# Attention's last two steps written out by themselves, and the experts' parameters made inside attention

## What was changed

Five things are done together.

- `steps` runs 24 bodies. What the bodies 24 and 25 did is written out for each engine, in another order, together with the routing of groups 8 to 10 and the rows of group 11; GpSimd's scatters are split around its inverse roots and exponentials, and some normalising and ranking goes from GpSimd to VectorE.
- `attention_over` waits for other events: the last group's rows, the last-but-one's logits and inverse root.
- The parameters are made by `raw_clamps` (ScalarE) and `make_parameters` (VectorE) in step 1 of attention, into tensors that live through both phases.
- The experts' second weights arrive with their bias and zeroes as one padded array, so that one transfer takes the place of two and of a memset on VectorE.
- `EARLY` goes from 7 to 6: one more shared group (six in place of five) is done inside the block loop.

```diff
     def attention_over(self, eng):
-        eng.wait_ge(self.s_ranks, self.NG - 2)
-        eng.wait_ge(self.s_hg, self.NG)
-        eng.wait_ge(self.s_carry, 2 * (self.NG - 2) + 1)
-        eng.wait_ge(self.s_mine, self.NG - 2)
+        eng.wait_ge(self.s_t1, self.NG)
+        eng.wait_ge(self.s_kept, self.NG)
+        eng.wait_ge(self.s_logit, self.NG - 1)
+        eng.wait_ge(self.s_rstd, self.NG - 1)
+
+    def raw_clamps(self, act):
+        act.wait_ge(self.s_par, self.PARAMETERS)
+        a.activation(self.raw_abs[:, :, :], self.par[:, 3:5, :], ACT.Abs).then_inc(self.s_raw, 1)
+        ...
+        a.activation(self.raw_exp[:, :, :], self.raw_abs[:, :, :], ACT.Exp, scale=-1.0).then_inc(self.s_raw, 1)
+        ...
+        a.activation(self.raw_abs[:, :, :], self.raw_exp[:, :, :], ACT.Ln, bias=1.0).then_inc(self.s_raw, 1)
+
+    def make_parameters(self, dve):
+        v.memset(self.sact[FI:FI + 1, :], 1.0)
+        dve.wait_ge(self.s_par, self.PARAMETERS)
+        ...
+        v.tensor_scalar(self.sw2[0:FI, :], self.sw2[0:FI, :], prm[:, self.SCALE, E1:E1 + 1], None, ALU.mult).then_inc(s_prm, 1)
...
-            for g in range(NSTEP + 2):
+            for g in range(NSTEP):
                 body(g, g % 2)
...
 # TensorE
             steps(pe, body)
+            end, s = NSTEP - 1, (NSTEP - 1) % 2
+            turn(end, 1)
+            r.rows(pe, r.NG - 2, p_t)
+            r.route(pe, r.NG - 3, p_p[0])
+            apply(end, s, 1)
+            ln2.to_columns(pe, end - 1)
+            output(end)
+            ln2.to_rows(pe, end)
+            r.prefix(pe, r.NG - 3, p_p[1])
+            ln2.to_columns(pe, end)
+            r.columns(pe, r.NG - 2, p_t)
+            pe.wait_ge(r.s_logit, r.NG - 2)
+            r.route(pe, r.NG - 2, p_p[0])
+            r.rows(pe, r.NG - 1, p_t)
...
 # ScalarE, in body
+                if g == 1:
+                    r.raw_clamps(act)
...
 # GpSimd
             steps(pool, body)
+            r.send(pool, r.NG - 4, range(0, 3))
+            r.exp_gap(pool, r.NG - 3)
+            r.send(pool, r.NG - 4, range(3, 5))
+            ln2.inverse_root(pool, NSTEP - 1)
+            r.send(pool, r.NG - 4, range(5, 6))
+            r.inverse_root(pool, r.NG - 2)
+            r.send(pool, r.NG - 4, range(6, 2 * GB))
...
 # VectorE, in body
+                if g == 1:
+                    r.make_parameters(dve)
...
             steps(dve, body)
+            end = NSTEP - 1
+            r.places(dve, r.NG - 4)
+            r.shares(dve, r.NG - 4)
+            negative_mean(ln2, 1, end - 1)
+            r.read_logits(dve, r.NG - 3, p_p[0])
+            r.choose(dve, r.NG - 3)
+            store_h(end - 1)
+            residual(end, end % 2)
+            r.masks(dve, r.NG - 3)
+            r.hots_before(dve, v, r.NG - 3)
+            ln2.statistics(dve, end)
+            r.statistics(dve, r.NG - 2)
+            negative_mean(ln2, 1, end)
+            r.read_prefix(dve, r.NG - 3, p_p[1])
+            r.ranks(dve, v, r.NG - 3)
+            r.normalise(dve, v, r.NG - 2)
+            r.number_rows(dve, v, r.NG - 2)
+            store_h(end)
+            r.places(dve, r.NG - 3)
+            r.shares(dve, r.NG - 3)
+            r.read_logits(dve, r.NG - 2, p_p[0])
...
 # second mixture
-        EARLY, PACE = 7, 18
+        EARLY, PACE = 6, 18
...
             r.attention_over(sp)
             sp.dma_start(blob[:, :, 0:DN], w["eW1"]).then_inc(s_w, 16)
-            sp.dma_start(blob[0:FI, :, DN:PR], w["eW2"]).then_inc(s_w, 16)
-            sp.wait_ge(s_set, SET)
-            sp.dma_start(blob[FI:HIDR, :, DN:PR], w["eb2"]).then_inc(s_b2in, 16)
+            sp.dma_start(blob[:, :, DN:WROW], w["eW2"]).then_inc(s_w, 16)
...
 # GpSimd
-            r.send(pool, NG - 3, range(0, 3))
+            r.send(pool, NG - 3, range(0, GB))
             r.inverse_root(pool, NG - 1)
             r.exp_gap(pool, NG - 2)
-            r.send(pool, NG - 3, range(3, 2 * GB))
-            r.send(pool, NG - 2, range(0, GB))
+            r.send(pool, NG - 3, range(GB, 2 * GB))
+            r.send(pool, NG - 2, range(0, 6))
             r.exp_gap(pool, NG - 1)
-            r.send(pool, NG - 2, range(GB, 2 * GB))
+            r.send(pool, NG - 2, range(6, 2 * GB))
             r.send(pool, NG - 1)
```

More of the change, by code:

```diff
@@ L1544, in __init__ @@
         self.number = sb("number", [MAXB, 1 + PERE])
+        self.prm = sb("prm", [FI, 8, E1 + 1])
+        self.tiny = sb("tiny", [FI, E1 + 1])
+        self.inv = sb("inv", [FI, E1 + 1])
+        self.raw_abs = sb("raw_abs", [FI, 2, E1 + 1])
+        self.raw_exp = sb("raw_exp", [FI, 2, E1 + 1])
+        self.raw_pos = sb("raw_pos", [FI, 2, E1 + 1])
+        self.clamp = sb("clamp", [FI, 2, E1 + 1])
+        self.sact = sb("sact", [FI + 1, N])
         self.pos = [sb(f"pos{i}", [ROWS, 2 * GB], U32) for i in range(RX)]
@@ L1548, in __init__ @@
             sem("const"), sem("set"), sem("hg"), sem("to_rows"), sem("rows_kept"))
-        self.s_par = sem("parameters_in")
+        self.s_par, self.s_raw, self.s_prm = sem("parameters_in"), sem("clamps_raw"), sem("parameters_made")
         self.s_stats, self.s_mv, self.s_var, self.s_rstd, self.s_xn, self.s_dup, self.s_ids = (
@@ L1557, in __init__ @@
             sem("posf"), sem("pos"), sem("odds"), sem("total"), sem("first_share"), sem("share"))
-    CONST, SET, PARAMETERS = 16 * 5, 8, 16 * 5
+    CONST, SET, PARAMETERS, MADE = 16 * 5, 8, 16 * 5, 7
+    SMALLEST = 2.0 ** -40
+    HIG, LOG, HIU, LOU, SLOPE, SLOPEB, LIFT, SCALE = range(8)
     def load(self, sp, w):
@@ L1569, in attention_over @@
     def attention_over(self, eng):
-        eng.wait_ge(self.s_ranks, self.NG - 2)
-        eng.wait_ge(self.s_hg, self.NG)
-        eng.wait_ge(self.s_carry, 2 * (self.NG - 2) + 1)
-        eng.wait_ge(self.s_mine, self.NG - 2)
+        eng.wait_ge(self.s_t1, self.NG)
[3 more added lines that the diff above has]
+    def raw_clamps(self, act):
+        a = self.nc.scalar
+        act.wait_ge(self.s_par, self.PARAMETERS)
+        a.activation(self.raw_abs[:, :, :], self.par[:, 3:5, :], ACT.Abs).then_inc(self.s_raw, 1)
+        act.wait_ge(self.s_raw, 1)
+        a.activation(self.raw_exp[:, :, :], self.raw_abs[:, :, :], ACT.Exp, scale=-1.0).then_inc(self.s_raw, 1)
+        act.wait_ge(self.s_raw, 2)
+        a.activation(self.raw_abs[:, :, :], self.raw_exp[:, :, :], ACT.Ln, bias=1.0).then_inc(self.s_raw, 1)
@@ new lines, in make_parameters @@
+    def make_parameters(self, dve):
+        v, par, b1, prm, tiny, s_prm = self.nc.vector, self.par, self.b1, self.prm, self.tiny, self.s_prm
+        v.memset(self.sact[FI:FI + 1, :], 1.0)
+        dve.wait_ge(self.s_par, self.PARAMETERS)
+        v.tensor_scalar(self.raw_pos[:, :, :], par[:, 3:5, :], 0.0, None, ALU.max)
+        v.scalar_tensor_tensor(tiny[:, :], par[:, 0, :], -1.0, par[:, 0, :], ALU.mult, ALU.max).then_inc(s_prm, 1)
+        v.tensor_tensor(prm[:, self.LIFT, :], b1[:, 1, :], par[:, 2, :], ALU.add)
+        dve.wait_ge(s_prm, 1)
+        v.tensor_scalar(tiny[:, :], tiny[:, :], self.SMALLEST, self.SMALLEST, ALU.is_lt, ALU.mult).then_inc(s_prm, 1)
+        dve.wait_ge(s_prm, 2)
+        v.tensor_tensor(prm[:, self.SLOPE, :], par[:, 0, :], tiny[:, :], ALU.add).then_inc(s_prm, 1)
+        dve.wait_ge(s_prm, 3)
+        v.reciprocal(self.inv[:, :], prm[:, self.SLOPE, :]).then_inc(s_prm, 1)
+        v.tensor_tensor(prm[:, self.SLOPEB, :], prm[:, self.SLOPE, :], b1[:, 0, :], ALU.mult)
+        dve.wait_ge(s_prm, 4)
+        v.tensor_tensor(prm[:, self.SCALE, :], par[:, 1, :], self.inv[:, :], ALU.mult)
+        dve.wait_ge(self.s_raw, 3)
+        v.tensor_tensor(self.clamp[:, :, :], self.raw_pos[:, :, :], self.raw_abs[:, :, :], ALU.add).then_inc(s_prm, 1)
+        dve.wait_ge(s_prm, 5)
+        v.tensor_tensor(prm[:, self.HIG:self.LOU:2, :], self.clamp[:, :, :], b1[:, :, :], ALU.subtract)
+        v.scalar_tensor_tensor(prm[:, self.LOG:self.SLOPE:2, :], self.clamp[:, :, :], -1.0, b1[:, :, :], ALU.mult, ALU.subtract)\
+            .then_inc(s_prm, 1)
+        dve.wait_ge(s_prm, 6)
+        v.tensor_scalar(self.sw2[0:FI, :], self.sw2[0:FI, :], prm[:, self.SCALE, E1:E1 + 1], None, ALU.mult).then_inc(s_prm, 1)
@@ L2177, in _ @@
             steps(act, body)
+            end = NSTEP - 1
+            probs_out(end, 1)
+            normalise(ln2, 1, end - 1)
+            r.keep_rows(act, r.NG - 2, p_t)
+            vec_out(end, 1)
+            scale_y(end - 1)
+            normalise(ln2, 1, end)
+            scale_y(end)
+            r.copy_x(act, r.NG - 2, p_t)
+            act.wait_ge(s_h, NSTEP)
+            r.copy_in(act, r.NG - 1)
+            r.repeat_rows(act, nc.scalar.copy, r.NG - 2)
+            r.keep_rows(act, r.NG - 1, p_t)
         @block.gpsimd
@@ L2383, in sem @@
             return signals[-1]
-        SMALLEST = 2.0 ** -40
         UP, DN, PR, WROW = FI, 2 * FI, 2 * FI + 128, 2 * FI + 128 + 8
-        HIG, LOG, HIU, LOU, SLOPE, SLOPEB, LIFT, SCALE = range(8)
```

(43 more changed lines are left out.)

## The program it belongs to

```python
# attention: 64 positions attend to one another at each of 95 steps, 8 heads of 64
q, k, v = h @ Wq, *split(h @ Wkv)
prob = softmax(max(-scale/2 * sqdist(q, k), -1.5 * scale * sqdist(q, k - mu)))
x = h + (prob @ v) @ Wo
h = layernorm(x)
# second mixture: each token goes to 2 of 16 experts, and all go to a shared expert
def swiglu5(h, alpha, gate_scale, up_shift, gate_clamp_raw, up_clamp_raw):
    g = clip(h[..., ::2], -softplus(gate_clamp_raw), softplus(gate_clamp_raw))
    u = clip(h[..., 1::2], -softplus(up_clamp_raw), softplus(up_clamp_raw))
    return g * sigmoid(g * alpha) * gate_scale * (u + up_shift)
...
w, idx = top_k(softmax(layernorm(h) @ gate_w + gate_b), 2)     # routing
```

## Baseline

| what | value |
|---|---|
| time, median of 3 runs | 2163.69 us (2162.25 to 2166.55) |
| profiled execution, its own time | 2154.22 us |
| its span in the profile | 2151.3 us |
| TensorE busy in the span | 1903.1 us (88%) |
| VectorE / ScalarE / GpSimd busy | 71% / 57% / 45% |
| mean granted TensorE clock | 0.945 of full speed |

### One profiled run, no edit

How to read it: one execution, slowest core, us unless ns; L and a number is a source line. 1 busy time by engine, 2 the same in 40 slices (tenths; PEclk the granted TensorE clock), 3 DMA queues, 4 the chain that set the end, 5 groups by cost and what they waited for, 6 DMA issues and landing times. The chain is left out here.

```text
span 2151.3 us, 46210 instructions
## 1 busy us (share of the span) xinstructions
PE 1903.1 (88%) x16314; PEld 1323.0 (61%) x16314; DVE 1527.7 (71%) x3461; ACT 1230.3 (57%) x2203; POOL 966.0 (45%) x870
## 2 busy tenths in 40 slices
PE   5889999799997999999999997999988889677772
PEld 4768888655554566666666654666665666456662
DVE  4533555668877999999999984776776667665555
ACT  2443444555554677767777775776666566335551
POOL 0000000035444888888888882013434433645552
PEclk9999999999999999999999999999999999698896
DMA  7975554589800000000000000000000000256565
GB/s 271 330 266 171 164 152 136 162 352 413 355 2 11 11 10 10 10 10 10 10 10 10 10 11 29 2 2 12 12 11 16 18 12 12 65 165 163 164 169 191
DMA packets 129742, 211.86 MB, mean 98 GB/s; under 512 B 28051, under 2 KB 97348, under 8 KB 120204
## 3 DMA queue, kind: packets, MB, share of 16 engines
q1 hardware_dynamic: 121004, 193.48, 26.8%
q0 software_dynamic: 6624, 12.70, 1.7%
q10 hardware_dynamic: 1920, 3.11, 0.4%
HBM read 98.97 MB, written 111.44 MB: 98 GB/s over the span
## 5 line engine op out<-in xcount | busy, mean ns | idle before, releaser
L1274 POOL TENSOR_TENSOR b_pool_c<-b_pool_b 128x512 f32<-128x512 f32 x384 | 492.3, 1291 | 109.4 <-ACT b_pool_b L1201 62.3
L1201 ACT ACTIVATE b_pool_b<-b_pool_a,c_b 128x1024 f32<-128x1024 f32 x384 | 436.6, 1150 | 176.7 <-DVE b_pool_a L1437 160.0
L1437 DVE TENSOR_TENSOR b_pool_a<-b_p_s,c_shares 128x1024 f32<-128x1024 f32 x384 | 454.3, 1215 | 52.3 <-PE b_p_s L1040 47.3
L1038 PE MATMUL b_p_s<-c_x_hi,c_w_hi 128*128 128x512 f32 x384 | 294.8, 768 | 6.0 <-DVE b_pool_a L1437 6.0
L1045 PE MATMUL b_p_y<-b_pool_c,c_w 128*128 128x512 f32 x384 | 195.8, 591 | 0.0
L1045 PE MATMUL b_p_p<-b_pool_c,c_w 128*128 128x512 f32 x384 | 194.8, 591 | 0.0
L1215 POOL MEMSET b_ln_power<- 96x4 f32 x1 | 0.1, 97 | 412.9 <-POOLq L67 412.9
L701 POOL TENSOR_TENSOR d_ln_rstd<-d_ln_var,d_ln_power 128x2 f32<-128x2 f32 x48 | 33.8, 705 | 308.8 <-DVE d_ln_var L697 308.8
L2690 POOL DMA_INDIRECT e_again<-e_by,e_xb x111 | 108.8, 980 | 108.0 <-ACT e_by L2667 70.6
L1326 DVE TENSOR_TENSOR b_pool_b<-b_p_s,b_decay 96x384 f32<-96x384 f32 x256 | 124.6, 546 | 39.8 <-PE b_p_s L909 39.6
L1039 PE MATMUL b_p_s<-c_x_lo,c_w_hi 128*128 128x512 f32 x384 | 152.7, 398 | 0.0
(11 more groups left out here) (352 smaller groups left out, 4543.8 us busy)
## 6 DMA issues: line engine op xcount, KB each, us to landing
slots<-b_pool_c SPq DMA_DIRECT2D x55, 1040.0 KB, 25.3
e_wb<-e_weights SPq DMA_DIRECT2D x111, 164.0 KB
band_scratch<-a_work SPq DMA_DIRECT2D x16, 1024.0 KB, 5.4
a_work<-z_scratch SPq DMA_DIRECT2D x64, 256.0 KB, 3.3
a_work<-band_scratch SPq DMA_DIRECT2D x16, 1023.5 KB, 7.8
z_scratch<-a_work SPq DMA_DIRECT2D x56, 256.0 KB, 2.3
a_raw<-in_Wc SPq DMA_DIRECT2D x16, 512.0 KB, 6.1
e_xb<-slots SPq DMA_DIRECT2D x111, 65.0 KB
```

What stands on the lines that cost most here:

```text
L1038: nc.tensor.matmul(p_h[q % SLOTS][:, 0:WIDE], w1_hi[:, q, :], x_hi[s][:, :], start=True, stop=False)
L1201: nc.scalar.activation(hid[q % SLOTS][:, :, :], gelu_in[q % SLOTS][:, :, :], ACT.Gelu, bias=b1[:, q:q + 1]).then_inc(s_ge, 1)
L1274: nc.gpsimd.tensor_tensor(both[q % SLOTS][:, :], hid[q % SLOTS][:, 0, :], hid[q % SLOTS][:, 1, :], ALU.add).then_inc(s_bo, 1)
L1437: v.tensor_tensor(gelu_in[q % SLOTS][:, :, :], p_h[q % SLOTS][:, 0:WIDE].unsqueeze(1).to_broadcast([128, 2, WIDE]), shares[s][:, :, :], AL ...
```

## A guess before measuring

No engine is full; a chain through six queues from the last attention step to the first expert block bounds the stretch. Gaining 9 to 10 us less about 2 us in step 1 nets about 8: 2155.5 us, range 2148 to 2163.

## Timing with the edit

New time over old: 0.9964, so close to no change.

The changed kernel takes 2156.6 us, the kernel before timed beside it 2166.1 us (17 runs of each): the ratio is 0.9964, with a 95% interval from 0.9951 to 0.9977, or 7.8 us (5 to 11) less by that ratio; the two medians lie 9.5 us apart. That is faster, by 0.4%. Timed once more, beside the experiments, it was 0.9978 (0.9956 to 0.9999), or 4.7 us.

The account below looks back on a forecast made before the run.

Parts of the forecast that it names:

- The sum: From the drain to the first expert block: 9 to 10 us gained, about 2 us lost in attention step 1, net about 8.
- The split of the scatters around the inverse roots: Attention's drain: GpSimd's inverse root stands behind eight scatters, so the first normalisation after the last output waits 10.49 us.
- 3 to 4 us of work taken off GpSimd: GpSimd's queue after attention: the change takes 3 to 4 us of normalising and ranking off it.
- The fetches about 10 us ahead: Scatters before the loop: 41 us of scatters, 5 us of powers and a few waiting; slot fetches move about 10 us ahead.
- The loop about 12 us ahead, and one shared group of 3.5 us back into it: Block loop: starts about 12 us earlier, with one of seven shared groups, about 3.5 us, pushed into it.
- The parameters in attention step 1 cost about 2 us: Attention step 1: it now holds two table loads of 1.28 us and the parameters, costing about 2 us.
- Two rows were read loosely: Profile readings: TensorE two thirds busy in the block loop; some 5 us of parameters on VectorE after 1.87 us of memset.
- The way to the other side that was named: Loop gives back the early start, extra group costs in full, step 1 stalls 5 us or clock drops: about 2168 us; slower 0.13.

## Afterwards

### Why the prediction was right about the time, and where its sum was not

The forecast was a gain of 8 us; the measured one is 7.8 us (0.9964, 0.9951 to 0.9977), and 4.7 us in a second timing. The main cause of the outcome is the rewritten drain. With only that drain, its barrier and the padded array of weights, the parameters still made behind the barrier and seven early shared groups, the ratio is 0.9982 (0.9967 to 0.9997), or 3.9 us, half of the gain; with six early groups as well it is 0.9946 (0.9926 to 0.9966). The parameters made in attention, with the padded array, gave 0.9987 (0.9971 to 1.0002) and the six early groups alone 1.0003 (0.9989 to 1.0016), which can't be told from nothing. The padded array did not run alone.

What the drain changes can be read in the traces. Normalising, ranking and copying of routed rows goes from GpSimd to VectorE and ScalarE, so that GpSimd is busy for 38.4 to 39.1 us from the first to the last of the 32 scatters in the seven traces with the new drain, and for 43.2 to 44.3 us in the four with the old. In three traces of the change the table of blocks, behind which VectorE does most of the shared groups that precede the loop, is ready 52.4, 53.6 and 55.5 us behind the last attention exponential, against 56.5 and 56.8 us in two of the kernel before. No run puts this work alone back on GpSimd, so that it makes the gain is read from the traces and not shown.

The sum came out right in part by luck: it took the loads of the blocks' rows, which wait for all scatters, to be a bound of the loop's start, 10 us earlier. They moved by about 5 us, and they do not bound it. In all eleven traces TensorE goes from the last early shared group into the first block without a pause, 10.5 to 19.1 us after the first load of rows was issued.

Point by point:

- *The split of the scatters around the inverse roots would bring the last normalisation, and with it the last group's rows, forward.* This step failed, and with it the reading under it, that the normalisation waits 10.49 us because the inverse root stands behind eight scatters. In the kernel before the statistics were ready 13.8 us behind the last exponential and the root began at 15.1, so the scatters cost it 1.3 us; after its end VectorE's queue held the normalisation for another 1.9 us. The wait ahead of the normalisation fell to 7.85 us, but the rows of the last group are kept 24.8 to 25.4 us behind the last exponential in three traces, and 25.0 to 25.1 us before. With the eight scatters put back in one piece ahead of the roots the rows came at 24.1 us and the ratio was 0.9956 (0.9940 to 0.9972), no worse. The new order does five of the eight scatters while the last output and its statistics are still being made, so that GpSimd waits 3.34 us for the statistics; and in all the traces with this drain ScalarE stands 2.2 to 3.0 us ahead of the copies that feed the last output, which was not there before.
- *3 to 4 us of work taken off GpSimd.* The right mechanism, mis-sized: it is 5.2 us of busy time, of the 5.75 us by which the stretch of the scatters got shorter in the first pair of traces.
- *The fetches about 10 us ahead.* The term was twice too large. The sum had 48 us from the first scatter to the last: 41 for the scatters, 5 for five powers, and some 2 left for the waiting. Measured it is 52.5 us (52.6 and 54.4 in two more traces): 41.9 for the scatters, 6.0 for six powers and 4.6 of waiting for statistics. The fetches moved from 66.2 and 67.3 to 60.8, 60.9 and 62.9 us behind the last exponential.
- *The loop about 12 us ahead, and one shared group of 3.5 us back into it.* The loop started 81.3 and 85.9 us behind the last exponential before and starts at 72.5 to 75.3 us now, 9.3 us earlier in the mean. By the traces some 3.5 us of that are the group, 2.8 us the earlier table of blocks, and 2.1 us a standstill of VectorE and ScalarE ahead of the loop, which is 3.90 and 7.76 us long on ScalarE in the two traces of before and 3.57 to 3.98 us in the three of the change; that last part need not be the change's. The group's price was right: with only the number of early groups changed the loop took 200.4 us in place of 196.6 and 197.0.
- *The parameters in attention step 1 cost about 2 us.* Right: step 1 takes 20.26 us in place of 17.93. What they bring behind attention is no more than that as far as the runs show. With the drain and six early groups kept and the parameters made behind the barrier the ratio was 0.9946, so the half of the change that makes the parameters inside attention can't be told from nothing. The price is two loads of ScalarE's table, 1283 ns each, one for the logarithm and one to go back to the exponential. The Trainium skill, ScalarE: Activation LUTs, section What ACT_TABLE_LOAD costs, gives about 1283 ns for a load and some 1380 ns of drain with it. The trace repeats the load but not the drain: the instruction before the load ended at 1358.29, the load began at 1358.31 and the next instruction began at 1359.60. The Trainium skill, ScalarE: Activation LUTs, section Table sets: the hidden batching unit, names a set that holds both functions, with which the two would need one load. In this kernel the trace shows two in step 1.
- *Two rows were read loosely.* TensorE is busy for 147 of 194 us in the block loop of the kernel before, three quarters and not two thirds. The 5 us that the parameters were said to take on VectorE behind the barrier are 5.2 us with the memsets in them (1871.86 to 1877.01).

The way to the other side that was named, a loop that gives the early start back, happened in part: the loop is 2.0 us longer in the mean (200.3, 200.9 and 195.3 us in three traces of the change, 196.6 and 197.0 in two of before), and part of the early start is lost in it.

What stays open: with the new drain, six early groups gave 0.9946 to 0.9978 in four timings and seven gave 0.9982 and 0.9993 in two, though six alone give nothing. The intervals mostly overlap, that of the whole change with seven (0.9975 to 1.0012) takes in no gain at all, and the loop's length, 192 to 203 us over all traces, hides 3 us in either direction. Whether the smaller number pays only where the routing ends early has not been shown.

### What to carry to other kernels

Where a fixed number of transfers issued from one engine must end before the next stage, add up everything else that this engine does between the first and the last of them, but first see whether the next stage waits for them at all: here TensorE's first instruction of the loop never waited for them. Splitting the transfers around other work only helps if what that work waits for is ready by then. An instruction moved out of a critical stretch into a busy loop costs there too: price both ends before calling it free. And when a trace is 12 us from its kernel's median, compare stages from a mark behind the noisy part, and more than one trace of each.

### What the runs showed of the hardware

Attention takes about 501 or about 508 us from its first step to its last, in traces of the same program. Most of the difference is in every second step from the ninth on: these took 19.6 to 22.7 us in one trace of the kernel before, 20.8 in the mean, and 19.4 to 22.4 us in the other, 21.6 in the mean; the fifteenth step, for one, took 19.64 against 22.09. The steps between are all 25.6 to 26.1. TensorE's granted clock over the 24 steps was 0.95 of full speed in the first and 0.93 in the second (windows of the two traces: us, busy us of TensorE, its weight loads, VectorE, ScalarE and GpSimd, granted clock, DMA share, GB/s).

```profile
1332.60:1839.60 507.00, 457.40 (x6026) 325.22 (x6018) 356.88 (x1243) 331.12 (x738) 171.58 (x232) 0.95 0.03 10
```

```profile
1338.70:1852.90 514.20, 457.40 (x6023) 320.64 (x6016) 356.88 (x1243) 332.08 (x737) 170.23 (x232) 0.93 0.03 10
```

VectorE and TensorE are busy for the same time in both and GpSimd within 1.4 us; what is longer is the idle time between. Of the nine other traces, less what step 1 pays for the parameters, three have the short form, five the long and one lies between. The clock is 0.95 in all four short ones and 0.93 or 0.94 in the others; whether the clock makes the difference was not tested. So a difference of 7 us in attention says nothing of the code.

The two loads of the table and the parameters, the same instructions, cost step 1 of attention 2.33 us in the four traces of two programs (the change, and the change with seven early groups), and 3.93 to 3.95 us in those of two others (the parameters alone, and the change with the scatters in one piece). And between the table of blocks and the loop VectorE and ScalarE stood still together, in seven of the eleven traces and for 3.6 to 8.0 us, with no event in the trace that ends it, near the time at which the loads of the experts' weights are issued. Both traces of the kernel before and all three of the change have it, and four of the other kernels' traces do not; its cause is open.
